# Two rows of a first norm spread from one partition by a matmul, a bias sum on GpSimd set later, and small copies moved from ScalarE to VectorE

## The edit

The first norm's two rows (scale and shift) are loaded once into one partition instead of into all 128, and a matmul with a column of ones spreads them into a bank of PSUM, from which VectorE reads them. That matmul stands among the warm-up transposes of TensorE, of which there are 24 instead of 30. GpSimd's first residual sum moves from behind unit (0, 0) to behind unit (0, 6); the chunks 12 and 13, whose low parts GpSimd made ahead of its first unit, now come behind that unit. The two further copies of the last 32 columns are made by VectorE, two batch rows at a time, in the first norm too; ScalarE takes chunks 2 and 3 behind its copies of the transposed norm instead of ahead of them.

```diff
-WARM_UP = 30
+WARM_UP, ROW_AT = 24, 2
...
 DVE_LOWS = range(14, 16)
-POOL_FIRST = 14
+POOL_FIRST = 12
 CHUNKS_A_STEP = 2
...
 T_BY_DVE = {(0, 1, 0)} | {(1, p, 0) for p in range(PAIRS)}
-POOL_SKIPS = ((0, 0), (0, 6))
+POOL_SKIPS = ((0, 6),)
 SPLIT_LATER = (2, 8)
...
         rest1 = sb("rest1", [CR, C])
-        row = sb("row", [P, 10, C])
+        row = sb("row", [P, 8, C])
+        ln1 = sb("ln1", [1, 2 * C])
+        ones = sb("ones", [1, P])
         b1c = sb("b1c", [P, 2 * FT])
...
             pool.memset(warm[:, :], 0.0).then_inc(pool_const, 1)
-            pool.wait_ge(pool_const, 3)
+            pool.memset(ones[:, :], 1.0).then_inc(pool_const, 1)
+            pool.wait_ge(pool_const, 4)
...
                             low(later.pop(0))
-                    if (a, p) == (0, 0):
+                    if (a, p) == (0, 6):
                         residual(0)
...
             nc.scalar.dma_start(ident[:, :], ident_d).then_inc(ident_in, 16)
-            nc.scalar.dma_start(row[:, 0:2, :], rows[0:2].unsqueeze(0).broadcast_to([P, 2, C])).then_inc(ln1_in, 16)
-            for i in range(4):
+            nc.scalar.dma_start(ln1[:, :], rows[0:2].rearrange("r c -> (r c)").unsqueeze(0)).then_inc(ln1_in, 16)
+            for i in range(2):
                 high(i)
-            act.wait_ge(pool_const, 3)
-            for b in range(B):
-                act.wait_ge(scaled, b + 1)
-                nc.scalar.activation(n_ext[:, b, C:C + 2 * CR].rearrange("p (s c) -> p s c", s=2),
-                                     n_ext[:, b, P:C].unsqueeze(1).broadcast_to([P, 2, CR]), ACT.Copy).then_inc(ext_ready, 1)
+            act.wait_ge(pool_const, 4)
             norm_halves(0)
-            for i in range(4, 6):
+            for i in range(2, 6):
                 high(i)
...
             pe.wait_ge(ident_in, 16)
-            for _ in range(WARM_UP):
+            for i in range(WARM_UP):
                 nc.tensor.transpose(pS0[:, 0:P], ident[:, :], ident[:, :])
+                if i == ROW_AT:
+                    pe.wait_ge(pool_const, 4)
+                    pe.wait_ge(ln1_in, 16)
+                    mm(pS1[:, 0:2 * C], ones[:, :], ln1[:, :], True, True).then_inc(ln1_full, 1)
             norm_transposes(0)
...
+            def norm_row(i):
+                return pS1[:, i * C:(i + 1) * C] if i < 2 else row[:, i - 2, :]
+
             def norm_centre(k):
...
                     nc.vector.scalar_tensor_tensor(out=n_ext[:, b, 0:C], in0=xc[:, b, :], scalar=mv[:, b, 0:1],
-                                                   in1=row[:, 2 * n, :], op0=ALU.subtract, op1=ALU.mult).then_inc(centred, 1)
+                                                   in1=norm_row(2 * n), op0=ALU.subtract, op1=ALU.mult).then_inc(centred, 1)
...
                     nc.vector.scalar_tensor_tensor(out=n_ext[:, b, 0:C], in0=n_ext[:, b, 0:C], scalar=rstd[:, 1, b:b + 1],
-                                                   in1=row[:, 2 * n + 1, :], op0=ALU.mult, op1=ALU.add).then_inc(scaled, 1)
-                if n > 0:
-                    for b in range(b0, b1):
+                                                   in1=norm_row(2 * n + 1), op0=ALU.mult, op1=ALU.add).then_inc(scaled, 1)
+                    if b % 2 == 1:
                         dve.wait_ge(scaled, B * n + b + 1)
-                    nc.vector.tensor_copy(n_ext[:, b0:b1, C:C + 2 * CR].rearrange("p b (s c) -> p b s c", s=2),
-                                          n_ext[:, b0:b1, P:C].unsqueeze(2).broadcast_to([P, b1 - b0, 2, CR])).then_inc(
-                                              ext_ready, b1 - b0)
+                        nc.vector.tensor_copy(n_ext[:, b - 1:b + 1, C:C + 2 * CR].rearrange("p b (s c) -> p b s c", s=2),
+                                              n_ext[:, b - 1:b + 1, P:C].unsqueeze(2).broadcast_to([P, 2, 2, CR])).then_inc(
+                                                  ext_ready, 2)
...
             norm_stats(0)
-            dve.wait_ge(ln1_in, 16)
+            dve.wait_ge(ln1_full, 1)
             norm_centre(0)
```

More of the change, by code:

```diff
@@ L251, in yout @@
             return pY[b // 2][:, (b % 2) * C:(b % 2) * C + C]
-        ident_in, ln1_in, rows_in, const_in, ctx_in, wA_in, wB_in, kv1_in, stored = (
-            sem(n) for n in ("ident_in", "ln1_in", "rows_in", "const_in", "ctx_in", "wA_in", "wB_in", "kv1_in", "stored"))
+        ident_in, ln1_in, ln1_full, rows_in, const_in, ctx_in, wA_in, wB_in, kv1_in, stored = (
+            sem(n) for n in ("ident_in", "ln1_in", "ln1_full", "rows_in", "const_in", "ctx_in", "wA_in", "wB_in", "kv1_in", "stored"))
         x_in = [sem(f"x_in{i}") for i in range(2)]
@@ L323, in _ @@
             sp_eng.dma_start(wo[0][:, :, :], wo1.rearrange("(t p) n -> p t n", p=P)).then_inc(wA_in, 16)
-            sp_eng.dma_start(row[:, 2:10, :], rows[2:10].unsqueeze(0).broadcast_to([P, 8, C])).then_inc(rows_in, 16)
+            sp_eng.dma_start(row[:, :, :], rows[2:10].unsqueeze(0).broadcast_to([P, 8, C])).then_inc(rows_in, 16)
             for i in range(LAYER_1, len(CHUNKS)):
@@ L381, in residual @@
                 pool.tensor_tensor(xb[:, :, :], xc[:, :, :],
-                                   row[:, 6 + f, :].unsqueeze(1).broadcast_to([P, B, C]), ALU.add).then_inc(xb_ready, 1)
+                                   row[:, 4 + f, :].unsqueeze(1).broadcast_to([P, B, C]), ALU.add).then_inc(xb_ready, 1)
             def normalise(u):
```

## The computation

```python
# x (32, 128, 160), context (32, 128, 256); 20 heads of 64
n = _layer_norm(x, ln1_g, ln1_b)                              # the norm of the change
x = x + _attention(n, n, a1_wq, a1_wk, a1_wv, a1_wo, a1_bo)   # a1_bo: the bias of residual(0)
n = _layer_norm(x, ln2_g, ln2_b)
x = x + _attention(n, context, a2_wq, a2_wk, a2_wv, a2_wo, a2_bo)
x = _geglu_ff(_layer_norm(x, ln3_g, ln3_b), ff_w1, ff_b1, ff_w2, ff_b2) + x
# then a second layer: cross attention, 20 heads of 8, with the context cut into text (77) and the rest
```

## Baseline

| what | us |
|---|---|
| time, median of 3 runs | 261.92 (261.48 to 263.08) |
| the profiled execution's own time | 262.83 |
| its span, slowest core (core 4) | 261.0 |
| spans of cores 0 to 7 | 260.6, 257.2, 255.9, 258.2, 261.0, 255.4, 255.4, 259.3 |
| busy on core 4: TensorE, VectorE, ScalarE, GpSimd | 240.0, 151.8, 143.0, 128.6 |
| mean granted TensorE clock, cores 4 and 6 | 0.974, 0.993 |

### One profiled run, no edit

One profiled execution on the slowest core, in us unless ns is written; L12 is line 12 of the kernel. 1 busy time (PEld: TensorE's weight loads), 2 busy tenths in 40 slices (PEclk: granted clock), 3 DMA queues, 4 the chain that ended last, 5 costly groups with the idle time before them and its releaser, 6 DMA issues.

```text
span 261.0 us, 5557 instructions; the slowest of 8 cores (255.4 to 261.0 us)
## 1 busy us (share of the span) xinstructions
PE 240.0 (92%) x2006; PEld 195.3 (75%) x2006; DVE 151.8 (58%) x348; ACT 143.0 (55%) x488; POOL 128.6 (49%) x142
## 2 busy tenths in 40 slices
PE   5589978999999989988999999999979998899994
PEld 5357757778888868866788888877759886677773
DVE  0724676665555984725655555453294248799863
ACT  1555654655655653446856666354434537776760
POOL 0367828358783775404633663433452985773000
PEclk9956997999999999999999999999999999999999
DMA  7889898063330000300100000000000000000000
GB/s 69 208 184 247 185 288 267 8 182 89 89 90 2 3 0 0 116 0 1 39 3 3 0 3 0 4 0 0 3 16 1 3 0 0 3 3 15 3 16 25
DMA packets 11147, 14.11 MB, mean 54 GB/s; under 512 B 1008, under 2 KB 7920, under 8 KB 11120
## 3 DMA queue, kind: packets, MB, share of 16 engines
q1 hardware_dynamic: 10832, 13.53, 19.6%
q10 hardware_dynamic: 288, 0.23, 1.5%
HBM read 13.43 MB, written 0.33 MB: 53 GB/s over the span
## 4 chain that ended last, share of the span: by engine, by line
PE 69%; DVE 10%; DMA 8%; ACT 5%; POOL 4%; issue 2%; SPq 0%; DVEq 0%; POOLq 0%
PE pA L665 15%; PE pB L665 13%; PE pY L665 12%; PE pS L665 10%; PE pO L665 7%; PE pT_ L743 6%; DMA row<-in_rows 6%; ACT prob L527 3%; DMA xc<-in_x 3%; PE pY L971 2%; DVE nmx L1089 2%; PE pT_ L971 1%; DVE prob L1049 1%; DVE oT L1109 1%; POOL prob L388 1%
## 5 line engine op out<-in xcount | busy, mean ns | idle before, releaser
L527 ACT ACTIVATE prob<-pS,nmx 128x128 f32<-128x128 f32 x160 | 56.3, 379 | 27.6 <-DVE nmx L1089 27.6
L388 POOL TENSOR_TENSOR prob<-prob,rden 128x512 f32<-128x512 f32 x40 | 40.9, 1044 | 51.3 <-DVE rden L1098 51.1
L1089 DVE TENSOR_REDUCE nmx<-pS 128x4 f32<-128x512 f32 x40 | 25.7, 685 | 33.1 <-PE pS L665 33.1
L518 ACT ACTIVATE pT<-pT_ 128x512 f32<-128x512 f32 x29 | 17.6, 607 | 33.1 <-PE pT_ L743 33.0
L527 ACT ACTIVATION_READ_ACCUMULATOR prob<-pS,nmx 128x1 f32 x160 | 34.8, 217 | 0.0
L743 PE MATMUL pT_<-ident,prob 128*128 128x128 f32 x160 | 24.7, 277 | 3.6 <-POOL prob L388 2.2
L1083 DVE COPY kT<-pB 128x512 f32<-128x512 f32 x20 | 13.8, 690 | 21.9 <-PE pB L665 21.9
L665 PE MATMUL pS<-kT,qT 64*128 64x128 f32 x320 | 24.2, 292 | 1.6 <-ACT prob L527 1.3
L743 PEld LDWEIGHTS pT_<-ident,prob 128*128 128x128 f32 x160 | 19.1, 141 | 8.0 <-issue 3.3
L665 PEld LDWEIGHTS pS<-kT,qT 64*128 64x128 f32 x320 | 20.3, 194 | 6.2 <-issue 5.8
L665 PE MATMUL pO<-pT,V 128*64 128x128 f32 x320 | 21.9, 279 | 0.7 <-ACT pT L518 0.7
(11 more groups left out here) (243 smaller groups left out, 564.2 us busy)
## 6 DMA issues: line engine op xcount, KB each, us to landing
staging<-in_k SPq DMA_DIRECT2D x5, 320.0 KB, 10.2
staging<-in_v SPq DMA_DIRECT2D x4, 320.0 KB, 5.0
staging<-in_q SPq DMA_DIRECT2D x3, 320.0 KB, 3.0
strA<-in_wo SPq DMA_DIRECT2D x1, 800.0 KB, 11.7
strB<-in_wo SPq DMA_DIRECT2D x1, 800.0 KB, 10.5
staging<-in_q_rest SPq DMA_DIRECT2D x3, 240.0 KB, 4.6
row<-in_rows SPq DMA_DIRECT2D x1, 640.0 KB, 14.5
staging<-in_w SPq DMA_DIRECT2D x2, 320.0 KB, 3.1
```

Of the source, the lines that this page charges most:

```text
L388: pool.tensor_tensor(v, v, rden[:, u % 2, hh, :].unsqueeze(2).broadcast_to([P, B, N]), ALU.mult).then_inc(norm_done, 1)
L518: nc.scalar.activation(pT[:, hh, :], pT_[:, :], ACT.Copy).then_inc(t_done, 1)
L527: last = nc.scalar.activation(prob[:, u % 2, hh, b * N:(b + 1) * N], pS[hh][:, b * N:(b + 1) * N], ACT.Exp, bias=nmx[:, u % 2, hh, b:b + 1 ...
L1089: nc.vector.tensor_reduce(nmx[:, u % 2, hh, :], pS[hh][:, :].rearrange("p (b n) -> p b n", b=B), AX.X, ALU.max, negate=True).then_inc(m_do ...
```

## Forecast, written ahead of the run

Two waits, GpSimd's for the rows and VectorE's for x, were taken to hold the kernel: 261.9 - 1.9 - 1.0 (clock) - 1.4 (first norm) = 257.6 us, a few tenths more for GpSimd's first unit: 257.3, range 254.5 to 260.0.

## On the chip

Run time stayed within half a per cent, down by 0.37%.

The changed kernel took 261.04 us (median of 19 runs, 258.79 to 261.53) against 261.8 us of the kernel before, beside it; the ratio of the mean times, without one execution of the kernel before in a slower state (289.78 us), is 0.9963, 95% interval 0.9947 to 0.998. So it gained 0.8 us where 4.6 were forecast, and 261.04 lies above the range of 254.5 to 260.0. The profiled execution took 260.75 us, and its cores spanned 254.7, 256.0, 254.0, 255.9, 259.0, 256.4, 254.6 and 256.2 us.

A forecast was written before the change was run, and what follows sets the result against it.

The forecast's parts named there:

- the later splitting of query chunks on ScalarE: First norm: ScalarE splits the query weights' chunks later; named as a cost inside the net 1.4 us, without its own size.
- the first norm's part: First norm: x sooner gains 2 us, against two VectorE copies (0.5 us) and later query splitting; net gain 1.4 us.
- The wait for the rows: Before unit 1: GpSimd's first residual sum waits for late norm and bias rows; moving it gains about 1.9 us.
- x sooner: First norm: VectorE idled 3.97 us for x's second half; without 160 KB of broadcast, half the wait, 2 us, is gained.
- The rival: Before the first norm's transposes: shorter warm-up, half clock 8 us more, costs 4 us; 263.3 us if x also late; no own chance.
- Which core sets the time: Whole kernel: cores 0 and 4 were slowest; core 4 limits the residual move's gain to about 1.9 us.

## Afterwards

### Why the prediction was wrong

The direction was right and the size was not: the forecast was a gain of 4.6 us, 257.3 us, and 0.8 us came, 261.04 us. The main cause: the change moves ScalarE's splits of the first query weights behind its copies of the transposed norm. With this one move undone and all else of the change kept, the kernel took 257.42 us. The move costs 3.6 us. The prediction named "the later splitting of query chunks on ScalarE" among the costs of the first norm's part, but its sum there (2 us for the earlier x, 0.5 us for two copies on VectorE, net 1.4) leaves it 0.1 us. So a part that was to gain 1.4 us cost 2.9 us: without it, with the residual sum's move alone, the kernel took 258.14 us.

- **The wait for the rows: right, and sized a little too small.** The prediction gave GpSimd's later residual sum 1.9 us, plus 1 us of TensorE's clock and a few tenths for unit 0, which no longer stands behind two low parts: 3.2 us in all. Alone it took the kernel from 261.9 to 258.14 us, 3.8 us. The bound that it read, that unit 1 cannot start before VectorE's reciprocals, held: unit 1 starts 0.3 us behind them, on core 4 at 36.53 instead of 39.32 us. The granted clock, in stretches of 5 us at 0.58 to 0.89 on some core or other between 35 and 45 us before, stayed at 1.00 there on all cores. How the 3.8 us divide among the three was not measured.
- **x sooner: right, and nearly all of it lost ahead of TensorE.** The prediction put half of the wait, 2 us, on the path. x was complete over 3 us sooner on core 4 and scaling began at 6.98 instead of 10.35 us, but the norm's transposes began only at 10.23 instead of 10.79 us (0.6 us sooner in the mean of the 8 cores), because TensorE was at its warm-up until then. The prediction counted the warm-up as six transposes shorter and gave the ones product in it no time; that product takes 1.43 us, and the warm-up ended 1.0 us later in the mean than before. With 12 warm-up transposes instead of 24 the norm's transposes began at 7.6 to 8.2 us and the time was 259.05 us, 2.0 us less. The prediction took the 2.51 us for which TensorE had stood idle ahead of these transposes as a danger for the clock; in the changed kernel TensorE did not idle there at all.
- **The query weights: the step that failed.** They were split at 9.15 us before, in ScalarE's idle time. Now they are split at 12.37 us on core 4, GpSimd's low part follows to 14.5 us, and TensorE stands idle 0.67 us in front of its first query product. The delay itself is 0.8 us. The larger part is the clock: on 5 of 8 cores it fell to half behind this wait, at once or about 2 us later at the next one, and a pass then starts every 0.42 us instead of every 0.23. With the wait kept and filled by five transposes, nothing else changed, no core's clock fell there and the kernel took 258.6 us: 2.4 of the 3.6 us go with the clock. The other 1.2 us stay with the delay; that difference is less than the spread of the filled kernel's six executions (257.0 to 259.35 us).
- **The rival: half right.** It said that the clock could be at half for 8 us more, at a price of 4 us, and took the shorter warm-up for the reason. The clock did fall early on more cores, 5 instead of 3. But these falls go with the wait for the query weights: over three profiled kernels with that wait and 24 warm-up transposes they were on 5, 3 and 2 of 8 cores, with 12 transposes on 5, and with 24 transposes and the wait gone or filled on none of 16.
- **Which core sets the time.** The prediction followed core 4 of one execution. The cores differ by the falls of their clock: in the changed kernel's profiled execution 254.0 us with none, 255.9 to 256.4 us with a short early one and one at 190 us, and 259.0 us on the core whose early fall was twice as long and which also began its first products 1.1 us later. With 8 cores one like the last is nearly always among them: the slowest core ended at 258.8 to 259.7 us, with a mean clock of 0.98, in 18 of 19 executions. With the idle time at 190 us filled, that fall was gone on all 8 cores and the changed kernel took 259.45 us. What decides on which cores the clock falls at 190 us, and how long an early fall lasts, stays open: with the residual's move alone the clock fell at 190 us on 7 of 8 cores, and that kernel was still 2.9 us faster than the changed one.

That the kernel with the splits put back comes within 0.2 us of the forecast is luck: the residual's move gained 3.8 us instead of 3.2, and what is left of the first norm's part 0.7 us instead of 1.4, less than the spread of the executions.

### What to carry to other kernels

When an input is brought sooner, follow each operand of the first product behind it, not only the input: the change brought x 3 us sooner and, by the late split of another operand, put the query product of the same stage 0.8 us further behind the key product. Price a small wait of TensorE in a stage that is already full of short waits by the clock behind it (here 2.4 us behind 0.67), and look at the time as that of the unluckiest of 8 cores. Work that is shifted on an engine "off the path" should be left in the idle time in which it stood: here ScalarE had 3.25 us of it.

### What the runs showed of the hardware

- A wait of 0.67 us in front of the first query product, in a stage in which TensorE also waits for 0.2 to 0.7 us at other places, was followed by a granted clock of 0.50 on 5 of 8 cores, for some 3 us or, as on core 4, from 15 to 21 us. The same wait in the same kernel was not followed by it on the other three cores, and from execution to execution other cores have the low mean clock; what decides it stays open. The Trainium skill, page "TensorE: Matmul & The Clock Gate", Part 1, says that the gate knows half and full rate, that the throttled state is the default and that activity releases it; the rows agree on the two levels (passes of 512 columns start 0.42 us apart behind the wait, 0.23 us apart in the kernel without it), and no run here tests which of them is the default.
- Transposes of the identity into an unused bank, put into idle time, kept the clock: five at 12 us (0 of 8 cores fell early instead of 5) and thirteen at 190 us (0 of 8 instead of 5). They cost nothing that the rows show, since the product behind them waited anyway (0.26 us of idle time left at 190 us).
- The load of two rows spread over 128 partitions, 160 KB, held back x by over 3 us on core 4: with the rows in one partition, 1.2 KB, all of x was there before 5 us instead of at 8. In the two profiled kernels with the spread load the statistics of the last two batch rows began at 6.4 to 8.0 us on the 16 cores; in the six with the other they had begun by 5.5 us on all 48.
